# A nine-tap deformable convolution on 8 cores: another order for hats, copies and gathers, eight taps turned, the last M in halves

**Profiler page.** One profiled execution on the slowest core, in us unless ns is written; L12 is line 12 of the kernel. 1 busy time (PEld: TensorE's weight loads), 2 busy tenths in 40 slices (PEclk: granted clock), 3 DMA queues, 4 the chain that ended last, 5 costly groups with the idle time before them and its releaser, 6 DMA issues.

```text
span 75.6 us, 1329 instructions; the slowest of 8 cores (74.5 to 75.6 us)
## 1 busy us (share of the span) xinstructions
PE 66.0 (87%) x444; PEld 43.3 (57%) x444; DVE 56.8 (75%) x107; ACT 49.0 (65%) x102; POOL 24.9 (33%) x49
## 2 busy tenths in 40 slices
PE   5997496779999999996999979979999998997940
PEld 2344473544464577773885747848885774755510
DVE  4437856998699096889999999999997288269720
ACT  1565399899632627999899995969941468229500
POOL 7930035864998423080000013234312005003200
PEclk9999999999999999999999999999999999999999
DMA  0879999910000000034441000000000000000001
GB/s 3 230 92 282 275 328 206 258 27 9 0 0 0 4 9 0 0 74 104 104 104 35 0 0 0 0 4 9 0 0 0 0 0 0 0 0 0 0 0 35
DMA packets 2902, 4.14 MB, mean 55 GB/s; under 512 B 880, under 2 KB 2448, under 8 KB 2768
## 3 DMA queue, kind: packets, MB, share of 16 engines
q1 hardware_dynamic: 2704, 4.00, 21.4%
q10 hardware_dynamic: 192, 0.06, 0.4%
HBM read 3.21 MB, written 0.07 MB: 43 GB/s over the span
## 4 chain that ended last, share of the span: by engine, by line
PE 49%; issue 12%; DVE 11%; ACT 10%; DMA 7%; POOL 3%; SPq 3%; POOLq 1%; DVEq 0%
DMA SELPH<-in_selph 7%; PE PSUM L637 7%; PE PSUM L516 5%; DVE HST L1150 4%; PE PSUM L485 4%; PE PSUM L839 3%; PE PSUM L793 3%; PE PSUM L615 3%; PE PSUM L821 3%; PE PSUM L504 2%; PE PSUM L476 2%; PE PSUM L597 2%; DVE MN L1193 2%; PE PSUM L831 2%; DVE HC L1161 2%
## 5 line engine op out<-in xcount | busy, mean ns | idle before, releaser
L1150 DVE TENSOR_TENSOR_SCAN HST<-DA,DBX 128x512 f32<-128x512 f32 x10 | 12.4, 1236 | 0.5 <-ACT DA L950 0.3
L1083 DVE TENSOR_TENSOR MB<-PSUM,WX 128x1024 f32<-128x1024 f32 x9 | 10.8, 1223 | 2.6 <-ACT WX L872 2.2
L637 PE MATMUL PSUM<-HC,WIDE 128*128 128x256 f32 x40 | 10.2, 382 | 0.0
L615 PE MATMUL PSUM<-BC,SELBC 128*128 128x256 bf16 x40 | 6.8, 273 | 1.4 <-DVE DBX L1136 0.5
L637 PEld LDWEIGHTS PSUM<-HC,WIDE 128*128 128x128 f32 x40 | 6.9, 190 | 1.0 <-DVE HC L1166 0.2
L1136 DVE TENSOR_TENSOR DBX<-PSUM,U 128x512 f32<-128x512 f32 x10 | 6.7, 665 | 0.0
L333 POOL TENSOR_TENSOR HS<-AB,HS 64x256 f16<-64x256 f32 x7 | 4.6, 673 | 5.7 <-DVE HS L1074 5.4
L433 PE MATMUL PSUM<-WARM 128*128 128x512 bf16 x14 | 5.5, 506 | 0.9 <-POOL WARM L309 0.9
L872 ACT ACTIVATE WX<-PSUM 128x512 f32<-128x512 f32 x9 | 5.3, 596 | 1.3 <-PE PSUM L476 1.3
L1161 DVE TENSOR_TENSOR HC<-HST,PSUM 128x512 f32<-128x512 f32 x9 | 6.1, 675 | 0.0
L615 PEld LDWEIGHTS PSUM<-BC,SELBC 128*128 128x128 f16 x40 | 3.4, 97 | 4.5 <-DVE HC L1161 1.2
(11 more groups left out here) (197 smaller groups left out, 148.2 us busy)
## 6 DMA issues: line engine op xcount, KB each, us to landing
WIDE<-in_wide SPq DMA_DIRECT2D x1, 1216.0 KB, 9.5
SMALLW<-in_small SPq DMA_DIRECT2D x1, 416.0 KB, 11.1
DTG<-DT SPq DMA_DIRECT2D x6, 64.0 KB, 2.0
U<-UP SPq DMA_DIRECT2D x6, 64.0 KB, 2.0
SELBC<-in_selbc SPq DMA_DIRECT2D x1, 256.0 KB, 10.4
FIRST<-in_first SPq DMA_DIRECT2D x1, 252.0 KB, 3.3
SELXY<-in_selxy SPq DMA_DIRECT2D x1, 192.0 KB, 4.7
SELPH<-in_selph SPq DMA_DIRECT2D x1, 192.0 KB, 5.6
```

The lines of the kernel that those rows point to most:

```text
L615: mm = pe.matmul(bank(to)[:, j * L:(j + 1) * L], SELBC[:, SJ * t + SU * u + j, :], scan_order(BC[:, g, :], g), start=True, stop=True)
L637: mm = pe.matmul(to, WIDE[:, W_SUMC if g < NG else W_SUMH, :], scan_order(HC[:, n % 2, j, :], g), start=(n == 0 and j == 0), stop=last)
L1083: dve.tensor_tensor(MB[:, t % M_RING, :, :], bank(HAT_BANKS[t % 2] + 1, 2).rearrange("p (c n) -> p c n", c=NC2), WX[:, t % 2, :].unsqueeze ...
L1150: dve.tensor_tensor_scan(HST[:, i, :, :].rearrange("p s n -> p (s n)"), DA[:, n % DA_RING, :, :].rearrange("p s n -> p (s n)"), DBX[:, i, ...
```

**Old kernel.**

| what | value |
|---|---|
| time, median of 3 runs | 77.69 us (77.22 to 77.84) |
| the profiled execution: its time, and the span of its slowest core | 77.36 us, 75.6 us |
| spans of the 8 cores | 74.5 to 75.6 us, granted clock 0.995 to 1.000 |
| busy share of the span: PE, DVE, ACT, POOL | 87%, 75%, 65%, 33% |
| M product on VectorE (L1083), 9 times | 1223 ns each, 10.8 us in all; idle before it 2.6 us, most until ACT WX L872 |
| WX copy on ScalarE (L872), 9 times | 596 ns each |
| gathers into B_GATHER (L516), passes of 256 columns | 56 |
| low halves on GpSimd (L333), 7 times | 673 ns each |
| copy to YG on ScalarE (L906) | 0.38 us |
| X1P activations on ScalarE (L913) | start at 25.20 us |

**Computes.**

```python
off = _conv2d(x, offset_w, offset_b, S, PAD).reshape(N, P, 2, HO, WO)      # P = 9 taps
dy, dx = (off[:, :, 0], off[:, :, 1])
py = dy + ky[None, :, None, None] + hh[None, None, :, None]
px = dx + kx[None, :, None, None] + ww[None, None, None, :]
sampled = _bilinear_gather(x, py, px)                                       # zero outside the image
y = jnp.einsum('ncphw,ocp->nohw', sampled, deform_w.reshape(COUT, CIN, P))
y = (y - running_mean) * (gamma * inv) + beta                               # per channel
return y * jax.nn.sigmoid(y)
...
x = _L0_conv_ref(x, ...)   # the layer above; x is (16, 32, 16, 16)
x = _L1_conv_ref(x, ...)   # four-direction selective scan plus a one-direction one, gated
x = _L2_conv_ref(x, ...)   # softmax attention over the 256 pixels
x = _L3_conv_ref(x, ...)   # the same with other weights
```

**Patch.** Three of the engines' programs are reordered, and two things are computed in another shape. On TensorE the last products of Z and the hats of tap 0 stand ahead of the third chunk of positions and of the wait for its selectors; the second half of Z for image 0 stands ahead of the fourth positions; the gathers of taps 0 and 1 move up between the hats of taps 3, 4 and 5. On ScalarE the copy of Z for image 0 moves up from behind the distances of chunk 4 to ahead of WX 2; WX 3 moves ahead of the whole hats of chunk 3, and WX 5 behind those of chunk 4. TURNED is 8, so tap 7 is gathered with 8 passes and only tap 8 directly. VectorE makes the last M in two halves, one for each chunk, and tap 8 is gathered in two halves, one on each side of the W_SUMCH product.

```diff
--- before.py
+++ after.py
@@ -29,7 +29,7 @@
 DXZ = 18
 DA_RING = 8
 M_RING = 6
-TURNED = 7
+TURNED = 8
 
 
 
@@ -492,20 +492,16 @@
                 x_hats(t)
                 y_hats(t)
 
-            def gather_direct(t):
-
-                if t == TURNED:
-                    pe.wait_ge(abs_ready, CHUNKS)
-                pe.wait_ge(m_ready, t + 1)
-                for ch in range(NC2):
-                    for h in range(SH):
-                        for b in range(NB):
-                            at = HALF * h + C * b
-                            mm = pe.matmul(bank(B_X1)[at:at + C, 0:L], Z[:, b, ch, t * C:(t + 1) * C],
-                                           MB[:, t % M_RING, ch, b * L:(b + 1) * L],
-                                           start=(t == TURNED and ch == 0),
-                                           stop=(t == K2 - 1 and ch == NC2 - 1), skip_group_check=True)
-                mm.then_inc(gather_done, 1)
+            def gather_direct(t, ch):
+
+                pe.wait_ge(m_ready, t + ch + 1)
+                for h in range(SH):
+                    for b in range(NB):
+                        at = HALF * h + C * b
+                        mm = pe.matmul(bank(B_X1)[at:at + C, 0:L], Z[:, b, ch, t * C:(t + 1) * C],
+                                       MB[:, t % M_RING, ch, b * L:(b + 1) * L],
+                                       start=(ch == 0), stop=(ch == NC2 - 1), skip_group_check=True)
+                return mm
 
             def gather(t):
 
@@ -540,15 +536,13 @@
             pe.wait_ge(ld_selph, 16)
             pe.wait_ge(pyh_ready, 1)
             positions(1)
+            for ch in range(NC2):
+                products_last(ch)
+            pe.wait_ge(ld_selxy, 16)
+            hats(0)
             pe.wait_ge(ld_selph_rest, 16)
             positions(2)
-            for ch in range(NC2):
-                products_last(ch)
             products(0, 0)
-            pe.wait_ge(ld_selxy, 16)
-            hats(0)
-            products(0, 1)
-
             pe.wait_ge(abs_ready, 2)
             pe.wait_ge(hi_ready, taps_of(1).stop)
             pe.wait_ge(lo_ready, 2)
@@ -556,19 +550,22 @@
 
             pe.wait_ge(zl_ready, 1)
             y_hats(1)
+            products(0, 1)
             positions(3)
             hats(2)
-            hats(3)
+            pe.wait_ge(lo_ready, 4)
+            x_hats(3)
+            pe.wait_ge(z_ready, 2)
+            gather(0)
+            y_hats(3)
+            hats(4)
             positions(4)
-            hats(4)
+            gather(1)
             hats(5)
             pe.wait_ge(lo_ready, 7)
             x_hats(6)
-            pe.wait_ge(z_ready, 2)
-            gather(0)
-            gather(1)
+            gather(2)
             y_hats(6)
-            gather(2)
             gather(3)
             hats(7)
             gather(4)
@@ -577,12 +574,14 @@
             y_hats(8)
             gather(5)
             gather(6)
-            gather_direct(7)
+            gather(7)
+            pe.wait_ge(abs_ready, CHUNKS)
+            gather_direct(8, 0)
 
             pe.wait_ge(yg_ready, 1)
             pe.wait_ge(ld_wide, 16)
             pe.matmul(bank(B_X1)[:, 0:L], WIDE[:, W_SUMCH, :], YG[:, :], start=False, stop=False, skip_group_check=True)
-            gather_direct(8)
+            gather_direct(8, 1).then_inc(gather_done, 1)
 
             step_weights()
             keep_warm(1)
@@ -888,15 +887,15 @@
             distances(2)
             whole_hats(2)
             keep_x(1)
+            keep_products(0)
             keep_x(2)
             distances(3)
+            keep_x(3)
             whole_hats(3)
-            keep_x(3)
             keep_x(4)
             distances(4)
-            keep_products(0)
+            whole_hats(4)
             keep_x(5)
-            whole_hats(4)
             keep_x(6)
             act.preload_act_table_set("silu_and_others")
             for t in range(7, K2):
@@ -1080,11 +1079,11 @@
                 dve.wait_ge(yhat_done, t + 1)
                 if t >= M_RING:
                     dve.wait_ge(gather_done, t - M_RING + 1)
-                dve.tensor_tensor(
-                    MB[:, t % M_RING, :, :], bank(HAT_BANKS[t % 2] + 1, 2).rearrange("p (c n) -> p c n", c=NC2),
-                    WX[:, t % 2, :].unsqueeze(1).to_broadcast([P, NC2, NB * L]), ALU.mult).then_inc(m_ready, 1)
-
-
+                for chs in ((0, NC2),) if t < K2 - 1 else ((0, 1), (1, NC2)):
+                    dve.tensor_tensor(
+                        MB[:, t % M_RING, chs[0]:chs[1], :],
+                        bank(HAT_BANKS[t % 2] + 1, 2).rearrange("p (c n) -> p c n", c=NC2)[:, chs[0]:chs[1], :],
+                        WX[:, t % 2, :].unsqueeze(1).to_broadcast([P, chs[1] - chs[0], NB * L]), ALU.mult).then_inc(m_ready, 1)
 
             dve.wait_ge(bn_sd, 1)
             dve.reciprocal(BNI, SD).then_inc(bn_ready, 1)
```

**Predicted.** TensorE, running without a pause from 15.97 to 25.13 us, was taken to set X1's start. 1.50 - 0.15 - 0.20 = 1.15 us earlier at X1, the rest shifting along, gave 76.55 us, range 76.0 to 77.3 us.

**Outcome.** About level: a run takes 0.41% less time than it did.

The changed kernel takes 77.03 us (median of 20 runs, 76.99 to 77.31), the kernel before, timed beside it, 77.33 us (20 runs, 77.06 to 77.89): a ratio of 0.9959, with a 95% interval of 0.9942 to 0.9975. It is 0.4% faster, where 1.5% was forecast. The spread shrank too, from 0.83 to 0.32 us. The profiled execution has a span of 75.2 us on its slowest core (core 7), 75.6 us before (core 4).

The account below looks back on a forecast made before the run.

Parts of the forecast that it names:

- TensorE sets when X1 can start, and every later stage hangs on X1: From 15.97 to 25.13 us TensorE runs without a pause while VectorE's products M (1.22 us each) keep up.
- 1.50 us taken out: TensorE's stretch before X1: gathers of taps 0 and 1 leave it (1.00 us), tap 7 takes 8 passes, not 16 (0.50).
- 0.20 us lost at YG: End of TensorE's stretch: YG waits for tap 7's gather, hidden only by half of tap 8 (0.50 us); about 0.2 lost.
- The earlier start, about 0.9 us, nearly cancels: ScalarE's chunk 3 hats, behind two copies but starting earlier: GpSimd's high halves and tap 5's hats only about 0.15 us later.
- They fall into idle time of TensorE: Gathers of taps 0 and 1 (1.00 us) fill TensorE's idle 1.07 us before tap 3's hats and 1.11 before third positions.
- The rival named beforehand: ScalarE's new order holds M 5 back over a microsecond; all 1.15 us lost, time 77.9 us; no separate chance given.

**Why the prediction was partly wrong.**

The words used here: PY are the tap positions, with whose making the stage begins; hats are the weights of the sampling, made by ScalarE, split by GpSimd into a high and a low half and spread by TensorE; WX is ScalarE's copy of a tap's x hats, M VectorE's product of the hats, Z the input times a tap's weights; a gather is TensorE's product of M and Z, YG the copy of the gathered sum, and X1 the result that opens the second layer.

**Outcome and main cause.** The change was forecast to take 1.15 us off, to 76.55 us; it took 0.30 us off, to 77.03 us. The forecast started from 77.69 us, the median of three runs; over 20 runs the kernel before took 77.33 us. The range of 76.0 to 77.3 us held the time by its width: the gain was about a quarter of the one forecast. The main cause of the 0.30 us is the late selector load: with the load of the third positions' selectors split off and issued earlier, and nothing else changed, the old kernel took 77.08 us, 0.07 us more than the changed kernel beside it (77.01 us). The main cause of the missing rest is that the hats of tap 5 start 1.1 us later than before, which eats what was taken out of TensorE's stretch of hats and gathers: on a core whose load is in time, X1 comes 18.78 us after the tap positions PY instead of 18.83 us.

**"TensorE sets when X1 can start, and every later stage hangs on X1": right.** Whatever part of the change was made or undone, time less the stretch from PY to X1P stayed between 58.23 and 58.28 us in six timings of five kernels.

**"1.50 us taken out" of the stretch, 0.20 us lost at YG: nearly right.** The gathers of taps 0 and 1 were to leave the stretch (1.00 us) and tap 7 to need half its passes (0.50 us), with 0.20 us lost again in a wait for the copy YG. On core 7 the stretch from the hats of tap 5 to the last gather shrank from 9.16 to 8.01 us, 1.15 us, where 1.30 us was forecast. The missing 0.15 us lies, but for 0.01 us, in gathers 2 and 3, which stood together (1.00 us for 16 passes) and now stand apart (0.57 us for 8, twice). The tail by itself was forecast at 0.30 us (8 passes fewer, less the wait for YG) and gave 0.29 us: with tap 7 turned (its two chunks summed by the later product instead of gathered twice) and the last M in halves and nothing else, PY to X1P fell from 18.83 to 18.54 us.

**"The earlier start, about 0.9 us, nearly cancels" ScalarE's new order: this step failed.** The prediction let the hats of tap 5 come only 0.15 us later, because the first hats would no longer wait for the load. Two things are wrong with it. Its own terms leave more: the two copies put ahead of chunk 3's hats take 0.60 us each, 1.20 us less 0.9 us is 0.3 us. And the earlier start was read off one core, the slowest of the profile, which had waited 1.11 us for the load. On that core the sum nearly holds (20.00 us from PY to X1P before, 18.79 us after, so 1.21 us gained where 1.15 us was forecast), but it had its positions 0.9 us earlier than the last cores, and those had no such wait. On the cores that set the time after the change there is no earlier start: their hats of tap 0 start 3.27 us after PY before and after, since they wait for VectorE's low half (0.67 us of TensorE idle in the changed kernel). The prediction never asked what else the hats of tap 0 wait for once the load is out of the way, nor looked at the other seven cores.

**"They fall into idle time of TensorE": this failed with it.** On core 7 TensorE waited 1.42 us in all between the second positions and the hats of tap 5 before the change, and 1.58 us after, with 16 passes of gathers 0 and 1 more to do in between. The passes taken out of the stretch were put ahead of it, and in sum no wait of the old kernel was filled. With only the first hats moved, without the early gathers, the waits were 1.98 us, so the gathers and what moved with them took up 0.40 us of waiting, but no more than the new order itself had opened.

**So the hats of tap 5 came 1.11 us later, measured from PY (10.70 against 9.59 us), not 0.15 us.** Three parts of it are measured. The hats of tap 0 put ahead of the third positions, alone, cost 0.30 us (9.89 us after PY): what used to fill TensorE's wait for the low half now stands behind it, and chunk 2's distances start 0.17 us later (4.34 against 4.17 us). Putting WX 3 ahead of the whole hats of chunk 3 costs 0.42 us: with this pair alone swapped back, the hats of tap 5 start 10.28 us after PY, and the time fell to 76.65 us. In the full change the whole hats of chunk 3 start at 14.40 instead of 13.33 us, GpSimd's high halves at 15.30 instead of 14.24 us, and the low half of tap 5 behind them. The last 0.39 us belongs to the rest of the new order, with the two early gathers and the copy of Z (0.59 us, now ahead of WX 2). In the kernel with the swap TensorE has no wait left between the hats of tap 3 and those of tap 5, which stand right behind gather 1, so its own added passes set them there; what the copy of Z costs was not taken apart.

**The rival named beforehand,** ScalarE holding M 5 back until all is lost (77.9 us), had the right engine and the wrong instruction (M 5 is the product for tap 5): what ScalarE held back were the hats of chunk 3, ahead of GpSimd and TensorE. With the swap the WX copy of tap 5 started as late as ever (17.25 against 17.24 us) and the time still fell.

**The split of the gain.** The four cores held up by the load had early positions (PY at 5.2 to 5.5 us), and the change gained up to 1.2 us on them. The cores with PY at 6.1 us gained 0.05 us. They are the slowest in both profiles of the changed kernel (spans of 75.2 and 75.3 us), and the slowest core had one of these two spans in 18 of the first 20 runs. By parts, on such a core: the hats of tap 0 ahead of the third positions cost 0.29 us when made alone (77.38 us), the turned tap and the last M in halves bring 0.29 us on top (77.10 us), and the early gathers and copies with ScalarE's new order 0.05 us (77.03 us).

In the kernel before, the selector load let TensorE go on at 7.93 us on core 1, and only at 8.54 us on core 4; it landed 5.0 and 5.6 us after its issue. The Trainium skill's page "DMA: Bandwidth & Descriptors", section "Latency and other measured facts", gives HBM access as 0.2 us on average and 2 us at high load. The 0.6 us between the two cores would fit between these figures, but the trace has the landing and not the access, and no run here shows what made it late.

**What to carry to other kernels.**

A gain read off the slowest core's wait is worth only as far as the next-slowest core: put every core on one clock (time from a common event of the stage) before summing, and see which cores never had the wait. When a wait is taken out ahead of an instruction, name the next thing it waits for; when a copy moves up on an in-order engine, follow what it pushes back through the other engines to the first instruction of the bound stretch. Matmuls taken out of a gapless stretch pay only if its first instruction does not start later by as much; so add up the engine's waits ahead of the stretch before and after, on the same core (here 1.42 and 1.58 us), and see whether any was filled.

**What the runs showed of the hardware.**

The 24 matmuls of the offset convolution have a median duration of 273 ns on core 4 and 421 ns on core 7 of the same execution, and together take 0.86 and 1.51 us, though the granted clock is 1.00, the level of 2.4 GHz, on both cores in the stretches from 4.4 to 6.0 us. That is a difference of 0.65 us between cores before the stage begins, larger than the whole measured change. In both profiles of the changed kernel the slowest core is one with the long duration (1.51 us), and in all six runs of the changed kernel's second timing the slowest core's span was 75.2 or 75.3 us. The eight warm-up matmuls ahead of it took 3.37 us (core 4) and 3.59 us (core 7).

The Trainium skill's page "TensorE: Matmul & The Clock Gate", "Part 1: The HAM clock gate", says that the array's default is 1.2 GHz and that the moment of the change to 2.4 GHz varies by ±500 ns. The durations here would agree with such a change falling before, within or after the offset convolution (0.86, 1.06 and 1.51 us on cores 4, 5 and 7 of the kernel before); no run here shows it in the granted clock, and none moved the warm-up to test it.
